# The y product of a recommendation kernel: 64 rows at a time on alternating row groups, in F32R parts

**Profiler page.** One profiled execution on the slowest core, in us unless ns is written; L12 is line 12 of the kernel. 1 busy time (PEld: TensorE's weight loads), 2 busy tenths in 40 slices (PEclk: granted clock), 3 DMA queues, 4 the chain that ended last, 5 costly groups with the idle time before them and its releaser, 6 DMA issues.

```text
span 627.1 us, 18003 instructions
## 1 busy us (share of the span) xinstructions
PE 580.9 (93%) x7035; PEld 438.0 (70%) x7035; DVE 409.2 (65%) x789; ACT 317.6 (51%) x711; POOL 396.8 (63%) x420
## 2 busy tenths in 40 slices
PE   0699899999999999999999999999999999999865
PEld 0565667677877777777777777777777777777554
DVE  3757877676766667676766677676766767676501
ACT  0135455656465555646455555656455555646321
POOL 3677767776777777677777776767676776720000
PEclk9979799999999999999999999999999999999989
DMA  8511331515151522515151421515151421503030
GB/s 273 167 27 45 69 64 46 88 36 85 45 86 35 82 48 45 85 36 87 44 86 36 74 56 40 87 33 86 41 87 34 74 56 39 87 22 54 20 45 2
DMA packets 95845, 39.96 MB, mean 64 GB/s; under 512 B 75985, under 2 KB 87633, under 8 KB 95697
## 3 DMA queue, kind: packets, MB, share of 16 engines
q1 hardware_dynamic: 82514, 26.05, 21.4%
q0 software_dynamic: 13312, 13.66, 11.4%
HBM read 30.75 MB, written 8.92 MB: 63 GB/s over the span
## 4 chain that ended last, share of the span: by engine, by line
PE 80%; ACT 7%; DMA 5%; DVE 5%; issue 2%; POOL 1%; SPq 0%; ACTq 0%; DVEq 0%
PE p_y L522 18%; PE p_u L473 10%; PE p_q L484 8%; PE p_z L543 7%; PE p_b L569 6%; PE p_b L576 6%; PE p_b L586 5%; PE p_b L597 3%; PE p_u L470 3%; DMA rows<-in_table,index 3%; ACT zc L630 3%; PE p_b L599 3%; PE p_b L602 3%; PE p_t L451 3%; PE p_a L512 1%
## 5 line engine op out<-in xcount | busy, mean ns | idle before, releaser
L417 POOL DMA_INDIRECT rows<-in_table,index x416 | 396.6, 953 | 157.5 <-issue 115.2
L522 PE MATMUL p_y<-ut,wy 65*128 65x512 f32 x256 | 126.3, 616 | 0.1
L646 ACT COPY ut<-p_u 64x512 f32<-64x512 f32 x128 | 74.3, 580 | 57.7 <-PE p_u L473 56.2
L855 DVE TENSOR_REDUCE y_sum<-y_sq 128x32 f32<-128x1024 f32 x64 | 78.1, 1220 | 30.1 <-ACT y_sq L683 29.3
L827 DVE TENSOR_TENSOR prod<-p_q,rows 128x512 f32<-128x512 f32 (+1 forms) x64 | 37.8, 590 | 82.0 <-PE p_q L484 82.0
L473 PE MATMUL p_u<-wsi_c,rows_n 128*128 128x192 f32 (+4 forms) x512 | 89.7, 320 | 0.0
L473 PEld LDWEIGHTS p_u<-wsi_c,rows_n 128*128 128x128 f32 x512 | 77.9, 194 | 16.0 <-issue 16.0
L868 DVE TENSOR_TENSOR feat<-p_y,y_rs 128x1024 f32<-128x1024 f32 x64 | 78.4, 1224 | 7.2
L683 ACT ACTIVATE y_sq<-p_y 128x1024 f32<-128x1024 f32 x64 | 65.6, 1025 | 24.4 <-PE p_y L522 23.7
L543 PEld LDWEIGHTS p_z<-feat 128*32 128x32 f32 x4096 | 45.6, 109 | 42.8 <-issue 36.6
L484 PE MATMUL p_q<-gram,et 128*128 128x128 f32 x416 | 62.3, 290 | 8.3 <-ACT et L637 8.3
(11 more groups left out here) (108 smaller groups left out, 756.0 us busy)
## 6 DMA issues: line engine op xcount, KB each, us to landing
products<-zs SPq DMA_DIRECT2D x64, 136.0 KB, 1.8
zb<-products SPq DMA_DIRECT2D x64, 136.0 KB
rows<-in_table,index POOLq DMA_INDIRECT x416, 2.4
dense_x<-in_dense SPq DMA_DIRECT2D x16, 128.0 KB
wl<-in_Wl_rows SPq DMA_DIRECT2D x1, 1280.0 KB, 12.1
wsi<-in_Wsi_blocks SPq DMA_DIRECT2D x1, 1248.0 KB, 5.4
w<-in_W SPq DMA_DIRECT2D x2, 512.0 KB
masks<-in_masks SPq DMA_DIRECT2D x1, 960.0 KB, 7.6
```

Source lines behind the costliest of these rows:

```text
L417: pool.indirect_dma_start(out=rows[:, j, g, :], out_offset=None, in_=a["table"], in_offset=bass.IndirectOffsetOnAxis(ap=index[:, n, t, g % ...
L522: last = nc.tensor.matmul(p_y[:, 512 * h:512 * h + 512], wy[:], ut[:, 4 * h:4 * h + 4, :].rearrange("d g c -> d (g c)"), start=True, stop= ...
L646: nc.scalar.copy(ut[0:D, GU // 2 * h:GU // 2 * (h + 1), :].rearrange("d g c -> d (g c)"), p_u[D * h:D * h + D, :]).then_inc(ut_ready, 1)
L855: nc.vector.tensor_reduce(y_sum[:], y_sq[:], AX, ALU.add).then_inc(y_summed, 1)
```

**Starting point.**

| | us |
|---|---|
| median of 3 runs | 632.09 (631.2 to 634.22) |
| the profiled execution | 628.93 |
| its span, first to last instruction | 627.1 |
| PE, DVE, ACT, POOL busy | 580.9, 409.2, 317.6, 396.8 |

**Computes.**

```python
x = layer_norm(dense_t @ Wd.T, gd, bd)
y = layer_norm(jnp.einsum('bnd,ed->bne', sparse_t, Ws), gs, bs)
y = jnp.einsum('bne,pn->bep', y, Wsi)
y = layer_norm(y, gsi, bsi)
y = jnp.swapaxes(y, 1, 2)
T = jnp.concatenate([x[:, None, :], y], axis=1)
Z = jnp.einsum('bnd,bmd->bnm', T, T)
Zflat = Z[:, TRIL_I, TRIL_J]
out = layer_norm(Zflat @ Wl.T, gl, bl)      # then masked to 384 columns
h = jnp.maximum(jnp.concatenate([z, r_dense_t], axis=1) @ W_top1 + b_top1, 0.0)
h = jnp.maximum(h @ W_top2 + b_top2, 0.0)
y = h @ W_top3
```

**Modification.** The bias leaves `ut`, and the product with `wy` is made in F32R on halves of the array.

- `wc_gs` holds the scaled centred weights twice, so that the transposed `wy` stands on partitions 0 to 63 and again on 64 to 127. DVE splits it once into `wy_high` (rounded to F32R) and `wy_low` (the rest, F32R).
- Per unit ACT rounds the whole of `p_u`, 128x512, to `ut_high` in one copy. DVE subtracts it from `p_u` into `ut_low`. This new DVE instruction stands ahead of `prod`.
- Per unit PE makes eight F32R products of 512 columns, two by two, the first of each pair on partitions 0 to 63 into the first bank of `p_y`, the second on 64 to 127 into the second: the bias (`bias_w` by `bias_c`), `wy_low` by `ut_high`, `wy_high` by `ut_high`, `wy_high` by `ut_low`. The bias pair waits for `y_ready` only, the next two for `ut_high`, the last for `ut_low`. Low by low is left out.
- The bias operands have four rows that are not zero in each half, with the high and low parts of bias and constant in all four combinations; the other 60 are zero. DVE makes them before the loop in nine instructions behind `units_ready`.
- One more small DMA (`row_mask`) is among the six that PE's first matmul waits for; `row_pick` (128x128) takes the place of `last_one` (128x65). The copy to row 64 of `ut` (1x1024) is gone.

```diff
+        bias_w = sb("bias_w", [128, E], F32R)
+        bias_c = sb("bias_c", [128, SQ, SQ * NP], F32R)
-        wy = sb("wy", [D + 1, E])
+        wy_high = sb("wy_high", [128, E], F32R)
+        wy_low = sb("wy_low", [128, E], F32R)
-        ut = sb("ut", [D + 1, GU, SQ * NP])
+        ut_high = sb("ut_high", [128, UH * NP], F32R)
+        ut_low = sb("ut_low", [128, UH * NP], F32R)
...
PE, y of a unit
                         after(pe, y_ready, k - 1)
                         for h in range(2):
-                            pe.wait_ge(ut_ready, 2 * k - 1 + h)
-                            last = nc.tensor.matmul(p_y[:, 512 * h:512 * h + 512], wy[:],
-                                                    ut[:, 4 * h:4 * h + 4, :].rearrange("d g c -> d (g c)"),
-                                                    start=True, stop=True)
+                            nc.tensor.matmul(p_y[:, 512 * h:512 * h + 512], bias_w[D * h:D * h + D, :],
+                                             bias_c[D * h:D * h + D].rearrange("r s c -> r (s c)"),
+                                             start=True, stop=False)
+                        pe.wait_ge(ut_high_ready, k)
+                        for w in (wy_low, wy_high):
+                            for h in range(2):
+                                nc.tensor.matmul(p_y[:, 512 * h:512 * h + 512], w[D * h:D * h + D, :],
+                                                 ut_high[D * h:D * h + D, :], start=False, stop=False)
+                        pe.wait_ge(ut_low_ready, k)
+                        for h in range(2):
+                            last = nc.tensor.matmul(p_y[:, 512 * h:512 * h + 512], wy_high[D * h:D * h + D, :],
+                                                    ut_low[D * h:D * h + D, :], start=False, stop=True)
                         last.then_inc(y_done, 1)
...
ACT, evacuation of p_u
-                        for h in range(2):
-                            nc.scalar.copy(ut[0:D, GU // 2 * h:GU // 2 * (h + 1), :].rearrange("d g c -> d (g c)"),
-                                           p_u[D * h:D * h + D, :]).then_inc(ut_ready, 1)
+                        nc.scalar.copy(ut_high[:], p_u[:]).then_inc(ut_high_ready, 1)
...
DVE, before the loop (behind units_ready)
+            dve.wait_ge(c_picked, 1)
+            nc.vector.tensor_copy(bs_high[:], p_b[:, E:2 * E]).then_inc(bias_chain, 1)
+            nc.vector.tensor_copy(c_high[:], p_u[:, 0:SQ * NP]).then_inc(bias_chain, 1)
...
+            dve.wait_ge(bias_chain, 9)
+            nc.vector.sem_inc(bias_ready, 1)
...
DVE, in each unit, ahead of prod
+                    if lag1:
+
+                        dve.wait_ge(ut_high_ready, k)
+                        nc.vector.tensor_tensor(ut_low[:], p_u[:], ut_high[:].bitcast(F32), ALU.subtract).then_inc(ut_low_ready, 1)
```

More of the change, by code:

```diff
@@ L122, in dlrm_kernel @@
         row_base = sb("row_base", [128, NT, 2])
-        last_one = sb("last_one", [128, D + 1])
+        row_pick = sb("row_pick", [128, 128])
+        row_mask = sb("row_mask", [128, 4])
+        bs_pick = sb("bs_pick", [E, 128])
+        bs_high = sb("bs_high", [128, E], F32R)
+        bs_low = sb("bs_low", [128, E])
+        c_high = sb("c_high", [128, SQ * NP], F32R)
+        c_low = sb("c_low", [128, SQ * NP])
+        bias_w = sb("bias_w", [128, E], F32R)
+        bias_c = sb("bias_c", [128, SQ, SQ * NP], F32R)
         nought = sb("nought", [1, 512], F32R)
@@ L127, in dlrm_kernel @@
         wc = sb("wc", [E, D])
-        wc_gs = sb("wc_gs", [E, D + 1])
-        wy = sb("wy", [D + 1, E])
+        wc_gs = sb("wc_gs", [E, 2, D])
+        wy_high = sb("wy_high", [128, E], F32R)
+        wy_low = sb("wy_low", [128, E], F32R)
         gram = sb("gram", [128, 128])
@@ L221, in dlrm_kernel @@
         wsi_ready = sem("wsi_ready")
-        u_const_done = sem("u_const_done")
+        bs_picked = sem("bs_picked")
+        c_picked = sem("c_picked")
+        bias_chain = sem("bias_chain")
+        bias_ready = sem("bias_ready")
         prepared = sem("prepared")
@@ L246, in dlrm_kernel @@
         u_done = sem("u_done")
-        ut_ready = sem("ut_ready")
+        ut_high_ready = sem("ut_high_ready")
+        ut_low_ready = sem("ut_low_ready")
         y_done = sem("y_done")
@@ L327, in dlrm_kernel @@
         assert [c for chunks in FOLD for c in chunks] == list(range(KC))
-        N_FIRST, N_X, N_TOP = 5, 3, 5
+        N_FIRST, N_X, N_TOP = 6, 3, 5
         block = ctx.enter_context(nc.Block())
@@ L341, in _ @@
             sp.dma_start(wsi[:], a["Wsi_blocks"]).then_inc(first_in, 16)
-            sp.dma_start(last_one[:], a["last_one"]).then_inc(first_in, 16)
+            sp.dma_start(row_pick[:], a["row_pick"]).then_inc(first_in, 16)
+            sp.dma_start(row_mask[:], a["row_mask"]).then_inc(first_in, 16)
             sp.dma_start(pair_gb[:], a["pair_gb"]).then_inc(fold_in, 16)
@@ L429, in _ @@
             pe.wait_ge(wc_ready, 2)
-            nc.tensor.transpose(p_t[0:D + 1, 0:E], wc_gs[:], eye[:])
+            nc.tensor.transpose(p_t[:, 0:E], wc_gs[:].rearrange("e h d -> e (h d)"), eye[:])
             nc.tensor.matmul(p_q[0:D, 0:D], wc[:], wc[:], start=True, stop=True)
             nc.tensor.matmul(p_q[D:2 * D, 0:D], wc[:], wc[:], start=True, stop=True).then_inc(wy_done, 1)
+            pe.wait_ge(bs_picked, 1)
+            nc.tensor.matmul(p_b[:, E:2 * E], bs_pick[:], eye[:], start=True, stop=True)
             pe.wait_ge(wsi_ready, 1)
-            nc.tensor.matmul(p_u[0:D + 1, 0:SQ * NP], last_one[:], wsi_c[:, 0:SQ, :].rearrange("r s p -> r (s p)"),
-                             start=True, stop=True).then_inc(u_const_done, 1)
+            nc.tensor.matmul(p_u[:, 0:SQ * NP], row_pick[:], wsi_c[:, 0:SQ, :].rearrange("r s p -> r (s p)"),
+                             start=True, stop=True).then_inc(c_picked, 1)
             pe.wait_ge(nought_ready, 1)
@@ L466, in body @@
                         pe.wait_ge(rows_ready, k)
-                        after(pe, ut_ready, 2 * (k - 1))
+                        if n == 0 and j == 1:
+                            pe.wait_ge(bias_ready, 1)
+                        after(pe, ut_low_ready, k - 1)
                         of = (j - 1) % UB
@@ L726, in _ @@
             nc.vector.tensor_copy(wc[:], p_b[:, 0:D]).then_inc(wc_ready, 1)
-            nc.vector.tensor_copy(wc_gs[:, D:D + 1], gs_bs[:, 1:2]).then_inc(prepared, 1)
+            nc.vector.tensor_scalar(wc_gs[:], p_b[:, 0:D].unsqueeze(1).to_broadcast([E, 2, D]), gs_bs[:, 0:1], None,
+                                    ALU.mult).then_inc(wc_ready, 1)
+            nc.vector.tensor_scalar(bs_pick[:], row_pick[:], gs_bs[:, 1:2], None, ALU.mult).then_inc(bs_picked, 1)
+            nc.vector.tensor_reduce(wsi_sum[:], wsi[:], AX, ALU.add).then_inc(prepared, 1)
             dve.wait_ge(prepared, 6)
-            nc.vector.tensor_scalar(wc_gs[:, 0:D], p_b[:, 0:D], gs_bs[:, 0:1], None, ALU.mult).then_inc(wc_ready, 1)
-            nc.vector.tensor_reduce(wsi_sum[:], wsi[:], AX, ALU.add).then_inc(prepared, 1)
-            dve.wait_ge(prepared, 7)
             nc.vector.scalar_tensor_tensor(out=wsi_c[:], in0=wsi_sum[:].unsqueeze(2).to_broadcast([128, NT * SPAN, NP]),
@@ L737, in _ @@
             dve.wait_ge(wy_done, 1)
-            nc.vector.tensor_copy(wy[:], p_t[0:D + 1, 0:E]).then_inc(prepared, 1)
+            nc.vector.tensor_copy(wy_high[:], p_t[:, 0:E]).then_inc(bias_chain, 1)
             for h in range(2):
@@ L741, in _ @@
                                         None, ALU.mult).then_inc(prepared, 1)
[L742 to L745, removed]
+            dve.wait_ge(bias_chain, 1)
+            nc.vector.tensor_tensor(wy_low[:], p_t[:, 0:E], wy_high[:].bitcast(F32), ALU.subtract).then_inc(prepared, 1)
+            dve.wait_ge(prepared, 11)
             nc.vector.sem_inc(units_ready, 1)
+            dve.wait_ge(c_picked, 1)
+            nc.vector.tensor_copy(bs_high[:], p_b[:, E:2 * E]).then_inc(bias_chain, 1)
+            nc.vector.tensor_copy(c_high[:], p_u[:, 0:SQ * NP]).then_inc(bias_chain, 1)
+            dve.wait_ge(bias_chain, 3)
+            nc.vector.tensor_tensor(bs_low[:], p_b[:, E:2 * E], bs_high[:].bitcast(F32), ALU.subtract).then_inc(bias_chain, 1)
+            nc.vector.tensor_tensor(c_low[:], p_u[:, 0:SQ * NP], c_high[:].bitcast(F32), ALU.subtract).then_inc(bias_chain, 1)
+            dve.wait_ge(bias_chain, 5)
+            nc.vector.tensor_scalar(bs_low[:], bs_low[:], row_mask[:, 1:2], None, ALU.mult).then_inc(bias_chain, 1)
+            nc.vector.tensor_scalar(c_low[:], c_low[:], row_mask[:, 3:4], None, ALU.mult).then_inc(bias_chain, 1)
+            dve.wait_ge(bias_chain, 7)
+            nc.vector.scalar_tensor_tensor(out=bias_w[:], in0=bs_high[:].bitcast(F32), scalar=row_mask[:, 0:1],
+                                           in1=bs_low[:], op0=ALU.mult, op1=ALU.add).then_inc(bias_chain, 1)
+            nc.vector.scalar_tensor_tensor(out=bias_c[:], in0=c_high[:].bitcast(F32).unsqueeze(1).to_broadcast([128, SQ, SQ * NP]),
```

(22 more changed lines are left out.)

**Predicted.** PE bound the kernel before, POOL's gathers would after: last `p_t` at 547.7 plus a tail of 51.2 gives span 599, plus 1.8 and 3.2 makes 604 us; own range 598 to 609.

**After the run.** New time over old: 0.9584, so faster.

The changed kernel takes 605.25 us (603.24 to 611.35, four runs), the kernel before 633.15 beside it: ratio 0.9584, interval 0.9525 to 0.9643 (the quotient of the two medians alone would be 0.956). By the ratio it is 4.2% faster; 604 was forecast. The profiled execution took 603.24, its span 601.4.

The account below looks back on a forecast made before the run.

Parts of the forecast that it names:

- The y block: PE's y products in each unit: row-group pairs overlap, 1.19 us against 1.84, so 0.65 us less per unit.
- the rival: PE's y products: row groups don't overlap, 2.12 us against 1.84, 18 us more, median 650; chance 0.16.
- The change of shape: PE between products of different tile shape: 0.10 us charged into the y block and 0.15 out of it.
- the fit without spare: Before PE's last y pair: `ut_low` ready at about 315.6, PE there at about 315.65, so PE need not wait.
- POOL's limit: POOL's gathers: 1.29 us each, 26 make 33.5 us a batch; the last gather begins at 545.05.
- The tail: From the last `p_t` to the span's end: 52.9 us less 1.75 for two y blocks, 51.2.
- PE after the change wants 32.65 us a batch: PE's need per batch of four units: 35.25 us before, less 0.65 in each unit.
- POOL sets the pace: Main loop: PE needs less than POOL's 33.5 us a batch, so it waits for gathers from about unit 6.
- PE's time counts one for one: PE's path before the change: busy for 93% of the span, almost no idle time, so savings count fully at first.
- `p_t` waits for gathers in most units: Sign at PE's first work of each unit: waits for POOL's gathers, with a PE share near 91%.
- The first rival: PE or DVE keeps the bound: 0.15 to 0.4 us saved per unit, span 601 to 617; chance 0.2.
- The head: Before the first `p_t`: added setup is covered by its 3.68 us wait for gathers; zero cost, at most 2 us.

Follow-up runs that it names:

- one row group: Changed kernel with all eight y products on rows 0 to 63, result not the reference's: 650.1 us, ratio 1.029 to the kernel before.
- fewer gathers: Changed kernel with the last gather of each unit left out from the second batch on, 22 instead of 26 a batch: 603.7 us, ratio 0.958.
- PE's work cut: Changed kernel without the DVE subtraction into `ut_low` and without the last pair of y products: 598.8 us, ratio 0.946.
- the wide `nought`: Kernel before with `nought`, the product of zeros that opens the sum of u, on 128 rows instead of one: 613.9 us, ratio 0.973.
- the halves in turn: Changed kernel with the four y products of rows 0 to 63, then those of 64 to 127, all behind the wait for `ut_low`: 624.0 us, ratio 0.989.

**Why the prediction was right, and where it was not.**

*The y block.* 1.19 us forecast, 1.14 measured; the overlap that I took from `p_z` by analogy holds. Its absence costs what the rival said (median 650 forecast, 650.1 measured with one row group), in part by luck: the block was 2.04 us and not 2.12, and the units grew by more than the block. The Trainium skill's rule, TensorEngine Tiling (Array Packing), Key Properties, that tiles work independently, agrees.

*The change of shape.* 0.29 us a unit estimated for `nought`, 0.28 measured up to L473. At the y block some of it falls outside what the sum counted: from the product ahead of it to its start PE takes 0.09 to 0.10 us more than before in j = 0 and j = 3, and in j = 0 the block behind it (`wd` by `dt`) 0.10 more. With a y block of 1.72 us to start from, j = 0 became only 0.40 us shorter (fewer gathers against before).

*`ut_high` and `ut_low`.* 0.58 and 0.68 forecast, 0.59 and 0.69 measured. PE waits 4.4 us in all for `ut_low`: the fit without spare held.

*POOL's limit.* 33.5 a batch was forecast; with PE's work cut a batch was 33.19, its median 32.88, with PE waiting for gathers. Last gather 545.05 forecast, 546.55 measured. The tail: 51.2 forecast, 601.4 - 550.73 = 50.7 measured. The last `p_t` was 3.0 us later than forecast, 1.5 by POOL and 1.5 by PE.

*The step that failed is "PE after the change wants 32.65 us a batch", and with it "POOL sets the pace".* PE without POOL's limit wants 33.41. The term 4 x 0.65 was taken off all four units alike, but in the run with fewer gathers j = 3 kept its 11 us and j = 0 gave 0.40; j = 1 and 2 gave 0.77 and 0.72. I had listed who queues behind the new wait on DVE and not followed them to ACT: `sd_e` waits for `var_g`, `y_sq` and `y_sd` stand behind it, then `h2`, `zc` and `et`. The premise that PE's time counts one for one was wrong there from the start: in j = 3 of every batch PE already waited 0.40 us for `et`. Of 2.6 us a batch, PE got 1.9. That the total came out right is luck: the two limits are nearly equal; had POOL been quicker, my number would have been some 15 us too low, as the run with fewer gathers shows (583 to 589 by my sum, 601.7 measured). The sign "`p_t` waits for gathers in most units" failed with it: 11 waits in 64 units. The first rival, PE or DVE keeps the bound, is thus half of what happened, at the very edge of its range.

*The head.* As forecast: the first `p_t` waits 2.93 us for its gathers (3.68 in the earlier trace rows).

Open: j = 3 stays at 11.04 us when `ut_low` is left out with fewer gathers. The rows put this down to `zc` waiting for the read of `zb` ahead of `et`; no run eased that read.

**What to carry to other kernels.**

When a saving falls in every stage of a loop, take it off stage by stage: the one whose length is set by another engine's queue gives it back as a wait. Follow a new wait through the queues of all engines, to the work that the waiting results hold up there. A total that comes out right does not prove the limit; take the suspected limit away and see whether the time moves. Look also for small waits that return in every round of the loop before the change, as the 0.40 us for `et` did: savings ahead of that wait were given back almost whole here (0.39 of 0.39 us with the wide `nought`, 0.67 of 0.71 with the short y block of j = 2). And compare stretches at the same granted clock before a difference is put down to an order of instructions.

**What the runs showed of the hardware.**

Products on different row groups started together although three products of the first group stood before the second group's in the program: the halves in turn took 1.15 us, as long as alternating pairs. The Trainium skill, TensorE: Matmul & The Clock Gate, Part 3, has matmuls start strictly in the program's order; this case's rows differ, and they decide. The order meant is that of kernel.py; the trace gives starts and not the order in which the products were handed to PE. On one row group an F32R product of 64 rows took 0.23 us, as long as one of 128 rows (0.234). A one-row product between full-height ones cost 0.28 us over a full-height product of zeros, from the transposes ahead of it to the next product's start (0.85 against 0.57).
